# Linear attention: phi read from the product's bank, the qkv product first in TensorE's turn, and the division moved to GpSimd

## What was changed

- ScalarE makes relu(-x) (`falls`) of q and k, then copies v, then makes exp(-falls), which is min(exp(x), 1). VectorE makes phi as max(x, 0) + exp(-falls), with x read from the product's PSUM bank. Before, it read exponentials and relus, both from SBUF.
- TensorE's product of q, k and v stands first in its turn with lag 12 (before: fifth, lag 11), and waits for the phi of the tile before, which now reads the bank.
- phi stands first in VectorE's turn (before: seventh of eleven, same lag).
- The division `att` is a step of GpSimd, lag 19, between the half sums and the products (before: a step of VectorE, lag 19).

```diff
@@ -207,7 +207,7 @@
         slot_out = sb("slot_out", [P, 4, ROW])


-        exps, relus = sb("exps", [P, 2, 2 * P]), sb("relus", [P, 2, 2 * P])
+        exps, falls = sb("exps", [P, 2, 2 * P]), sb("falls", [P, 2, 2 * P])
         phi = sb("phi", [P, 4, 2 * P])
         v_one = sb("v_one", [P, 4, HEADS * HV])
         kv = sb("kv", [P, 2, KV])
@@ -261,6 +261,7 @@
         a_bn, a_stats, a_std, a_rstd, a_normed = sem("a_bn"), sem("a_stats"), sem("a_std"), sem("a_rstd"), sem("a_normed")
         a_turned, a_ln_t, qkv_done, a_shift, halved = (
             sem("a_turned"), sem("a_ln_t"), sem("qkv_done"), sem("a_shift"), sem("halved"))
+        a_falls = sem("a_falls")
         a_exps, phi_ready, kv_ready, bo_added = sem("a_exps"), sem("phi_ready"), sem("kv_ready"), sem("bo_added")
         sums_done, read_done, reduced, q_turned, q_t_ready = sem("sums_done"), sem("read_done"), sem("reduced"), sem("q_turned"), sem("q_t_ready")
         state_done, state_ready, inter_done, total_done = sem("state_done"), sem("state_ready"), sem("inter_done"), sem("total_done")
@@ -492,7 +493,7 @@
                 def product_qkv(i, u):
                     q, k = u // QUAD, u % QUAD
                     pe.wait_ge(a_ln_t, i + 1)
-                    wait(pe, a_exps, i)
+                    wait(pe, phi_ready, i)
                     pe.matmul(psum[:, 1, 0:3 * P], ln_t[:, q, k * P:(k + 1) * P], wqkv[:, :], start=True, stop=False)
                     pe.matmul(psum[:, 1, 0:3 * P], part_ones[0:65, :], bias_parts[0:65, :], start=False, stop=True).then_inc(qkv_done, 1)

@@ -534,7 +535,7 @@
                     wait(pe, a_ln_t, least(i + 12, TILES))
                     pe.matmul(psum[:, 0, 0:P], att_t[:, u % 2, :], wo[:, :], start=True, stop=True).then_inc(o_done, 1)

-                staggered(pe, TILES, CHUNK_TILES, [(15, turn_q), (15, sums), (20, turn_att), (10, turn_ln), (11, product_qkv),
+                staggered(pe, TILES, CHUNK_TILES, [(12, product_qkv), (15, turn_q), (15, sums), (20, turn_att), (10, turn_ln),
                                                    (15, add_state), (18, read_state), (21, product_o)])
                 end_stage(pe, 5)

@@ -685,12 +686,13 @@
                 def elu_parts(i, u):
                     act_e.wait_ge(qkv_done, i + 1)
                     wait(act_e, phi_ready, i - 1)
-                    act_e.activation(exps[:, u % 2, :], psum[:, 1, 0:2 * P], ACT.Exp)
-                    act_e.activation(relus[:, u % 2, :], psum[:, 1, 0:2 * P], ACT.Relu)
+                    act_e.activation(falls[:, u % 2, :], psum[:, 1, 0:2 * P], ACT.Relu, scale=-1.0).then_inc(a_falls, 1)
                     wait(act_e, state_done, i - 3)
                     wait(act_e, kv_ready, i - 3)
                     act_e.activation(v_one[:, u % 4, :].rearrange("p (h e) -> p h e", h=HEADS)[:, :, 0:HD],
-                                     psum[:, 1, 2 * P:3 * P].rearrange("p (h d) -> p h d", h=HEADS), ACT.Copy).then_inc(a_exps, 1)
+                                     psum[:, 1, 2 * P:3 * P].rearrange("p (h d) -> p h d", h=HEADS), ACT.Copy)
+                    act_e.wait_ge(a_falls, i + 1)
+                    act_e.activation(exps[:, u % 2, :], falls[:, u % 2, :], ACT.Exp, scale=-1.0).then_inc(a_exps, 1)

                 def keep_q_t(i, u):
                     act_e.wait_ge(q_turned, i + 1)
@@ -786,7 +788,14 @@
                     pairs = read[:, u % 2, :].rearrange("p (n d) -> p n d", d=HD)
                     pool.tensor_tensor(pairs[:, :, 0:HD // 2], pairs[:, :, 0:HD // 2], pairs[:, :, HD // 2:HD], ALU.add).then_inc(halved, 1)

-                staggered(pool, TILES, CHUNK_TILES, [(17, halve), (14, products), (14, add_bo)])
+                def divide(i, u):
+                    both = intra[:, u % 2, :].rearrange("p (h e) -> p h e", h=HEADS)
+                    pool.wait_ge(den_done, i + 1)
+                    wait(pool, att_turned, i - 1)
+                    pool.tensor_tensor(att[:, u % 2, :].rearrange("p (h d) -> p h d", h=HEADS), both[:, :, 0:HD],
+                                      recip_den[:, u % 2, :].unsqueeze(2).broadcast_to([P, HEADS, HD]), ALU.mult).then_inc(att_ready, 1)
+
+                staggered(pool, TILES, CHUNK_TILES, [(17, halve), (19, divide), (14, products), (14, add_bo)])
                 end_stage(pool, 5)

             ffn(0, 2)
@@ -1111,10 +1120,11 @@
                 def make_phi(i, u):

                     dve.wait_ge(a_exps, i + 1)
+                    wait(dve, read_done, 3 * i - 9)
                     wait(dve, state_done, i - 3)
                     wait(dve, kv_ready, i - 3)
-                    dve.scalar_tensor_tensor(out=phi[:, u % 4, :], in0=exps[:, u % 2, :], scalar=1.0, in1=relus[:, u % 2, :],
-                                             op0=ALU.min, op1=ALU.add).then_inc(phi_ready, 1)
+                    dve.scalar_tensor_tensor(out=phi[:, u % 4, :], in0=psum[:, 1, 0:2 * P], scalar=0.0, in1=exps[:, u % 2, :],
+                                             op0=ALU.max, op1=ALU.add).then_inc(phi_ready, 1)

                 def keep_state(i, u):

@@ -1150,14 +1160,8 @@
                 def invert(i, u):
                     dve.wait_ge(total_done, i + 1)
                     both = intra[:, u % 2, :].rearrange("p (h e) -> p h e", h=HEADS)
+                    wait(dve, att_ready, i - 1)
                     dve.reciprocal(recip_den[:, u % 2, :], both[:, :, HD]).then_inc(den_done, 1)
-
-                def divide(i, u):
-                    both = intra[:, u % 2, :].rearrange("p (h e) -> p h e", h=HEADS)
-                    dve.wait_ge(den_done, i + 1)
-                    wait(dve, att_turned, i - 1)
-                    dve.tensor_tensor(att[:, u % 2, :].rearrange("p (h d) -> p h d", h=HEADS), both[:, :, 0:HD],
-                                      recip_den[:, u % 2, :].unsqueeze(2).broadcast_to([P, HEADS, HD]), ALU.mult).then_inc(att_ready, 1)

                 def add_x(i, u):
                     dve.wait_ge(o_done, i + 1)
@@ -1165,8 +1169,8 @@
                     xt = x[:, bass.ds(i, 1), :].rearrange("p a m -> p (a m)")
                     dve.tensor_tensor(xt, psum[:, 0, 0:P], xt, ALU.add).then_inc(att_added, 1)

-                staggered(dve, TILES, CHUNK_TILES, [(18, reduce_sums), (0, statistics), (16, read_sums), (19, add_inter),
-                                                    (16, keep_state), (19, invert), (13, make_phi), (22, add_x), (19, divide),
+                staggered(dve, TILES, CHUNK_TILES, [(13, make_phi), (18, reduce_sums), (0, statistics), (16, read_sums), (19, add_inter),
+                                                    (16, keep_state), (19, invert), (22, add_x),
                                                     (9, reciprocals), (1, aggregate)])
                 end_stage(dve, 5)

```

## The computation

```python
x = x + 0.5 * ffn(layernorm(x))          # mixture of experts, 8 experts, top 2
x = x + attention(layernorm(x))          # the stage that the change touches
x = x + 0.5 * ffn(layernorm(x))

def attention(x):                        # x: 8 x 1024 x 128, 16 heads of 8, chunks of 128 tokens
    q, k, v = phi(x @ Wq.T + bq), phi(x @ Wk.T + bk), x @ Wv.T + bv      # phi = elu + 1
    # carried from chunk to chunk: S = sum of k v, z = sum of k
    num = causal(q k) v + q S
    den = sum(q * (cumsum(k) + z))
    return (num / den) @ Wo.T + bo
```

## The kernel as it stood

| engine | busy us | share of the span |
|---|---|---|
| PE | 1244.3 | 81% |
| PEld | 1085.2 | 71% |
| POOL | 870.3 | 57% |
| DVE | 957.6 | 62% |
| ACT | 765.5 | 50% |

### Its profile

The page is one execution under the profiler, slowest core; times in us unless marked ns, Lnnn a source line. Parts: engine busy times, 40 slices in busy tenths (PEclk is TensorE's granted clock), DMA queues, the critical chain, the costliest instruction groups (busy, mean ns, idle before and its releaser), DMA issues.

```text
span 1539.1 us, 34317 instructions
## 1 busy us (share of the span) xinstructions
PE 1244.3 (81%) x9065; PEld 1085.2 (71%) x9066; DVE 957.6 (62%) x2565; ACT 765.5 (50%) x2531; POOL 870.3 (57%) x909
## 2 busy tenths in 40 slices
PE   4337999999999755988888667517999999999945
PEld 3327999999999744555555345406999999999944
DVE  4895444444444365899999997895444444444456
ACT  3404555555655555444444322603556555655545
POOL 0005777677767432898888663003777677767622
PEclk8858999999999966999999997956999999999968
DMA  7511111111111261000000000300111111111165
GB/s 187 192 48 33 45 47 45 43 47 45 45 43 47 57 161 40 1 1 0 0 0 0 1 1 1 103 7 21 45 45 45 42 48 45 45 43 47 40 174 166
DMA packets 83278, 78.79 MB, mean 51 GB/s; under 512 B 11424, under 2 KB 72480, under 8 KB 82848
## 3 DMA queue, kind: packets, MB, share of 16 engines
q1 hardware_dynamic: 65824, 42.04, 9.6%
q0 software_dynamic: 17408, 36.24, 8.4%
HBM read 47.28 MB, written 30.97 MB: 51 GB/s over the span
## 4 chain that ended last, share of the span: by engine, by line
PE 24%; DVE 18%; issue 9%; DVEq 5%; ACT 3%; DMA 1%; POOL 1%; ACTq 0%; POOLq 0%; SPq 0%
PE psum L449 7%; PE psum L452 6%; PE psum L460 6%; DVE wide L1135 3%; DVEq L1016 3%; DVE att L1159 3%; DVE phi L1116 1%; DVE hot_place L971 1%; DVE ln L1069 1%; DVE intra L1142 1%; DVE ln L1025 1%; DVE x L1166 1%; ACT squares L650 1%; PE psum L517 1%; PE psum L368 1%
## 5 line engine op out<-in xcount | busy, mean ns | idle before, releaser
L1040 DVE TENSOR_TENSOR act_t<-silu,psum 128x512 f32<-128x512 f32 x272 | 187.0, 687 | 293.6 <-ACT silu L622 293.4
L752 POOL DMA_INDIRECT out_dram<-slot_out,scatter_now x272 | 269.8, 992 | 163.1 <-DVE slot_out L1045 78.0
L745 POOL DMA_INDIRECT slot_h<-h_dram,gather_now x272 | 272.7, 1003 | 86.6 <-issue 70.5
L449 PE MATMUL psum<-slot_ht,ln 128*128 128x128 f32 x2176 | 299.5, 281 | 9.5 <-DVE ln L1025 2.7
L452 PE MATMUL psum<-slot_ht,ln_t 128*128 128x128 f32 x2176 | 289.1, 276 | 0.0
L460 PE MATMUL psum<-w_down,act_t 128*128 x2176 | 287.6, 275 | 1.2 <-DVE act_t L1040 1.2
L449 PEld LDWEIGHTS psum<-slot_ht,ln 128*128 128x128 f32 x2176 | 266.6, 193 | 25.6 <-DVE ln L1025 25.5
L452 PEld LDWEIGHTS psum<-slot_ht,ln_t 128*128 128x128 f32 x2176 | 266.5, 193 | 0.0
L460 PEld LDWEIGHTS psum<-w_down,act_t 128*128 128x128 f32 x2176 | 264.8, 192 | 1.6 <-issue 1.6
L622 ACT ACTIVATE silu<-psum 128x512 f32<-128x512 f32 x272 | 161.8, 595 | 170.6 <-PE psum L452 170.6
L1025 DVE COPY ln<-w_gate 128x512 f32 x272 | 115.1, 424 | 129.4 <-PE psum L452 125.5
(11 more groups left out here) (186 smaller groups left out, 1782.4 us busy)
## 6 DMA issues: line engine op xcount, KB each, us to landing
wide<-out_dram SPq DMA_DIRECT2D x64, 264.0 KB, 3.2
h_dram<-h SPq DMA_DIRECT2D x32, 256.0 KB, 2.2
slot_h<-h_dram,gather_now POOLq DMA_INDIRECT x272, 2.5
out_dram<-slot_out,scatter_now POOLq DMA_INDIRECT x272, 2.3
out_x<-x SPq DMA_DIRECT2D x16, 256.0 KB, 3.2
w_gate<-in_wg SPq DMA_DIRECT2D x1, 2048.0 KB, 8.1
w_up<-in_wu SPq DMA_DIRECT2D x1, 2048.0 KB, 12.5
w_down<-in_wd SPq DMA_DIRECT2D x1, 2048.0 KB, 16.9
```

The source lines that it names most:

```text
L449: pe.matmul(psum[:, 1 + u % 2, c * P:(c + 1) * P], gate_now[:, u % 2, c * P:(c + 1) * P], slot_ht[:, u % 2, :], start=True, stop=True)
L745: pool.indirect_dma_start(out=slot_h[:, u % 4, :], out_offset=None, in_=h_dram[:, :], in_offset=bass.IndirectOffsetOnAxis(ap=gather_now[:, ...
L752: pool.indirect_dma_start(out=out_dram[:, :], out_offset=bass.IndirectOffsetOnAxis(ap=scatter_now[:, u:u + 1], axis=0), in_=slot_out[:, u ...
L1040: dve.tensor_tensor(act_t[:, u % 2, :], silu[:, u % 2, :], psum[:, 3 + u % 2, :], ALU.mult).then_inc(act_done, 1)
```

## Timing with the edit

Faster: a run takes 1.5% less time than it did.

The changed kernel takes 1515.03 us (median of four runs, 1511.75 to 1519.52), against 1539.7 us for the kernel before on the same chip (1537.32 to 1543.3). The ratio is 0.9846, with a 95% interval of 0.9824 to 0.9867, so the gain of 1.5% is clear of the noise. The profiled execution is the fastest of the four, with a span of 1509.9 us against 1539.1 before: the two traces differ by 29.2 us where the medians differ by 24.7.

A forecast was written before the change was run, and what follows sets the result against it. GpSimd was to bound attention at 4.13 + 0.5 = 4.63 us per tile, a gain of 24 us over 63 tiles; the last tiles add 1 or 2 us, groups of eight give back perhaps 3: 1516 us, range 1508 to 1529.

The forecast's parts named there:

- phi was held by GpSimd: Attention, VectorE: phi stands 1.26 us while GpSimd works; with x in PSUM at most 0.4 us, freeing about 0.9 us per tile.
- the division was held too: Attention, VectorE: the division, same shape of inputs as phi, averages 744 ns; moving it frees 0.74 us per tile.
- GpSimd then sets the pace: Attention after the change: VectorE's work falls to some 3.6 us per tile, TensorE's turn fits in 4.2, so GpSimd bounds.
- the division is cheap there: Attention, GpSimd: the 128-column division should cost what its 128-column addition does, 0.46 us and up to 0.6.
- The 1.1 us for it: Division on GpSimd with strided, broadcast views costs 1.1 us: 5.2 us per tile, about 1551 us; chance of slower 0.06.
- a turn of 4.63 us: Attention, GpSimd's time per tile after the change: 4.13 + 0.5 us; sixty-three tiles take 292 us in place of 316.
- the early pace: Attention before the change: the first eight half sums went at 4.13 us per tile, with GpSimd hardly idle.
- 3 us in sum for the groups of eight: Attention, each group of eight: ScalarE's table loads and VectorE's small shift give back perhaps 3 us in sum.
- VectorE's slack of about a microsecond per turn: Attention after the change: VectorE has about a microsecond of slack per turn, so shift, perhaps still held, costs little.
- an even gain per tile: Attention, all 63 tiles: 4.63 us each after the change, 292 us in place of 316, a gain of 24 us.
- the average of 5.01 us: Attention before the change: the last of 64 half sums starts 315.9 us after the first, 5.01 us per tile.

## Looking back

### Why the prediction was right in its time and wrong in where the time came from

The forecast was 1516 us (1508 to 1529) and the time was 1515.03 us, but that agreement is luck: one term was 22.7 us too large and another some 20 us too small. Below, a half sum is GpSimd's addition of 576 columns, once per tile, and the interval between two of them is the length of a turn.

- **The main cause.** In the kernel before, the division on VectorE started 0.04 us behind GpSimd's products in the turns that are written out after the loop, and stood there 2.28 us instead of 0.27. A turn then took 6.54 us instead of 4.65. The change takes the division off VectorE and reads one input of phi from PSUM, so neither is held by GpSimd: the last 23 intervals between half sums fell from 132.8 to 102.1 us, while the 40 before them went from 187.1 to 190.7. Exchanging the division with the addition of x in the old kernel, and nothing else, gave 1511.25 us against 1538.94, a ratio of 0.9819 (0.9785 to 0.9853), which is at least as much as the whole change won (0.9846, 0.9824 to 0.9867).
- **Right: phi was held by GpSimd in the looped turns.** With x from PSUM, phi took 0.42 us (forecast: at most 0.4) in place of 1.26.
- **Half right: the division was held too.** The prediction took its mean, 744 ns, as what it costs in each tile. It was 0.27 or 0.28 us in the looped turns, and 2.27 or 2.28 us in 13 turns behind the loop.
- **Right: GpSimd then sets the pace, and the division is cheap there.** In the plain looped turns GpSimd works without a gap, and the division took 0.41 us (forecast: 0.46, up to 0.6). The 1.1 us for it, at which the kernel would have been slower, did not occur.
- **Mis-sized: a turn of 4.63 us.** It was 4.27 us. I added 0.5 us to the early pace of 4.13 us, but in that pace the 128-column addition on GpSimd stood 0.63 us and the half sum 1.46, against 0.45 and 1.41 after; and the division cost less than 0.5. Over 63 turns that is 22.7 us too much.
- **Mis-sized: 3 us in sum for the groups of eight.** The step that failed is that `shift`, a VectorE product of 8 columns made once per 8 tiles, would fall into VectorE's slack of about a microsecond per turn. VectorE had 0.54 us (busy 3.73 of 4.27), and `shift` was held 4.45 to 4.87 us: from one half sum over the division, the products and an addition to the end of the next half sum. Behind it GpSimd idled 3.21 to 3.87 us, six times, and these six intervals took 22.7 us more than six plain turns. Some 2.7 us more went into the one or two turns behind each, where TensorE's granted clock was 0.50 to 0.74. With the shift moved to GpSimd the kernel took 1495.72 us, 19.3 less. Before the change `shift` was held as well, but 1.84 us at most, with 2.33 us of idle time behind it. Why it was held so much longer after is open.
- **Wrong: an even gain per tile.** I took the average of 5.01 us as one pace. It was three: 4.13 us at first, 4.65 us plus 2.33 us of idle time per eight in the loop, 6.54 us at the end. The plain looped turns won 0.38 us each, and the longer gaps took it back: 154.2 us before, 154.9 after, for 32 tiles. The half sum at 628.77 us that I took as the first was the second; the first began at 624.69, so the average was 5.08.
- **Missed: the parts don't add up.** With the new order alone (the qkv product first in TensorE's list, phi first in VectorE's) the kernel took 1557.92 us, with phi from the bank added 1501.04, with the division on GpSimd added 1508.49, with both 1515.03. Each of these, the order alone too, is free of the division's 2.28 us behind the loop. The order by itself cost 19 us, since phi then met the products and was held up to 2.4 us; phi from the bank, or the division on GpSimd, ends most of that. Having both is worse than having phi from the bank alone: the division on GpSimd won 0.03 us per looped turn (4.30 to 4.27), lost 0.2 us per turn behind the loop (4.05 to 4.27), and raised the hold of the shift from 1.84 to 4.47 us.

### What to carry to other kernels

When two engines hold each other up, look at the start times of the two instructions, turn by turn, before moving work: a lead of 0.04 us decided between 0.27 and 2.28 us, and one exchange of neighbours in the order of a turn was worth 28 us. Split a stage by its paces before taking an average, the turns behind a loop above all. Look at the other engine's smallest held operations too: 8 columns once per 8 tiles cost 19 us here.

### What the runs showed of the hardware beyond that

- A hold can outlast one instruction. Begun during a half sum that was followed without a gap, `shift` (8 columns, two SBUF inputs) was let in only when GpSimd ran out of ready work, 4.45 to 4.87 us later, in all six cases of the changed kernel between 660 and 855 us. It need not: begun during the products it was let in at their end, 1.84 us later, although the addition followed without a gap (772.92 to 774.76, with phi from the bank and the division left on VectorE). And with the division on GpSimd but phi from SBUF, the shift began during the same half sum, with the same four GpSimd instructions behind it without a gap, and was let in at the end of that half sum, 0.50 to 0.61 us later, in all six cases. So a full GpSimd does not by itself explain the long hold; what makes the difference was not tried. One of the six short ones:

```profile
776.67 1.41 POOL L788 TENSOR_TENSOR wide<-wide 128x576 f32<-128x576 f32 x1
777.59 0.50 DVE L1116 SCALAR_TENSOR_TENSOR shift<-mean_var,rstd 128x8 f32<-128x8 f32 x1
778.03 0.41 POOL L794 TENSOR_TENSOR att<-intra,recip_den 128x128 f32<-128x128 f32 x1
...
778.40 2.17 POOL L775 TENSOR_TENSOR kv<-phi,v_one 128x1152 f32<-128x1152 f32 x1
```

- Not every VectorE operation is held. In the changed kernel the reduction of 576 columns took 0.74 us, the reciprocal of the denominator 0.24 us and the multiplication of 432 columns with one input in PSUM 0.61 us, both while GpSimd worked and while it was idle. The negation with one SBUF input was held: 1.16 us for 8 columns, where it took 0.17 us with GpSimd idle. The Trainium skill, "SBUF — State Buffer", section "SBUF: two separate sides", counts among the operations that need the shared ports those in a mode that uses two ports as well as those of two SBUF inputs; by that rule, the trace agrees if the negation runs in such a mode, which no run here shows.
- The gaps also went with a lower TensorE clock. In the changed kernel TensorE idled 2.75 us ahead of 743.68; behind that the granted clock was 0.50, the lower level of 1.2 GHz, for over 5 us, and the qkv product took 1.62 us in place of 0.81. Behind the other five gaps, after 2.63 to 3.03 us without work, the mean of 5.2 to 5.4 us was 0.67 to 0.74. In the kernel before, where TensorE had idled at most 1.53 us in the timeline around such a gap (700 to 708 us), the granted clock behind it was 1.00. Window of the changed kernel, with PE, PEld, DVE, ACT and POOL busy, then the clock, DMA share and GB/s:

```profile
743.60:749.00 5.40, 5.32 (x10) 2.92 (x11) 4.92 (x15) 1.02 (x4) 2.52 (x3) 0.50 0.00 0
```
